# Three waits moved in a two-layer attention and expert kernel: the block list before a context shift, an inverse deviation before three scatters, a turned copy before a second copy

**Profiler page.** How to read it: one execution, slowest core, us unless ns; L and a number is a source line. 1 busy time by engine, 2 the same in 40 slices (tenths; PEclk the granted TensorE clock), 3 DMA queues, 4 the chain that set the end, 5 groups by cost and what they waited for, 6 DMA issues and landing times.

```text
span 704.7 us, 15660 instructions
## 1 busy us (share of the span) xinstructions
PE 650.7 (92%) x5160; PEld 490.6 (70%) x5160; DVE 452.0 (64%) x1336; ACT 338.2 (48%) x738; POOL 382.2 (54%) x502
## 2 busy tenths in 40 slices
PE   7999999999999789999998699999999899999991
PEld 4566665665667669999996365556554699999990
DVE  3676788888877758887789568776664133334434
ACT  3444454454443244444666456766553354444440
POOL 5312265765756744556667566676645245545552
PEclk9999999999999779999999999999999999999996
DMA  6831102202210258888882310000002788888875
GB/s 182 236 65 11 9 19 30 36 18 32 34 27 24 57 175 251 255 261 256 261 262 76 93 32 26 24 31 28 27 24 61 248 278 271 254 266 270 278 228 167
DMA packets 102118, 91.34 MB, mean 130 GB/s; under 512 B 52952, under 2 KB 85848, under 8 KB 101720
## 3 DMA queue, kind: packets, MB, share of 16 engines
q1 hardware_dynamic: 88679, 70.25, 35.4%
q0 software_dynamic: 8640, 17.84, 7.2%
q10 hardware_dynamic: 4721, 2.27, 1.2%
HBM read 69.14 MB, written 22.72 MB: 130 GB/s over the span
## 4 chain that ended last, share of the span: by engine, by line
PE 70%; DVE 14%; ACT 4%; issue 4%; POOL 3%; DMA 3%; SPq 2%; POOLq 0%; DVEq 0%; ACTq 0%
PE pair L1540 39%; PE pair L1874 12%; PE pair L1543 8%; PE pair L1937 5%; DVE sm L1268 4%; DVE smax L1264 4%; PE pair L1665 2%; PE pair L1680 2%; DMA xr<-xs_sorted 1%; POOL y_tok L699 1%; DVE bns L1214 1%; POOL xs_sorted L625 1%; ACT L926 1%; POOL rstd L603 1%; PE pair L1605 1%
## 5 line engine op out<-in xcount | busy, mean ns | idle before, releaser
L699 POOL DMA_INDIRECT y_tok<-ysb,xr x142 | 138.6, 976 | 117.1 <-DVE ysb L1145 56.8
L625 POOL DMA_INDIRECT xs_sorted<-xa,slot_i x128 | 131.3, 1025 | 86.5 <-DVE slot_i L1051 51.2
L1540 PE MATMUL pair<-xT,w_all 128*128 128x256 f32 (+1 forms) x640 | 138.1, 360 | 0.0
L1540 PEld LDWEIGHTS pair<-xT,w_all 128*128 128x128 f32 x640 | 108.8, 195 | 9.5
L1874 PEld LDWEIGHTS pair<-w_all,hT 128*128 128x128 f32 x852 | 107.2, 193 | 4.8 <-issue 1.7
L1874 PE MATMUL pair<-w_all,hT 128*128 128x128 f32 x852 | 108.9, 277 | 1.2 <-DVE hT L1131 0.9
L876 ACT ACTIVATE hT<-pair,w_all 128x256 f32<-128x256 f32 (+1 forms) x160 | 62.3, 447 | 72.8 <-PE pair L1540 72.0
L1123 DVE COPY xT<-pair 128x256 f32<-128x256 f32 (+1 forms) x80 | 31.4, 393 | 90.0 <-PE pair L1543 86.2
L939 ACT ACTIVATE hS<-pair,w_sh 128x512 f32<-128x512 f32 x64 | 44.0, 687 | 56.0 <-PE pair L1540 55.3
L1540 PE MATMUL pair<-xeT_all,w_sh 128*128 128x512 f32 x128 | 68.5, 618 | 0.0
L1937 PE MATMUL pair<-hS,w_sh 128*128 128x512 f32 x128 | 65.9, 597 | 0.0
(11 more groups left out here) (222 smaller groups left out, 1084.6 us busy)
## 6 DMA issues: line engine op xcount, KB each, us to landing
w_all<-in_w SPq DMA_DIRECT2D x40, 578.0 KB, 4.6
w_all<-in_w SPq DMA_DIRECT2D x40, 450.0 KB, 4.2
xa<-y_tok SPq DMA_DIRECT2D x32, 256.0 KB, 4.2
xr<-xs_sorted SPq DMA_DIRECT2D x62, 130.0 KB
y_tok<-ysb,xr POOLq DMA_INDIRECT x142
xs_sorted<-xa,slot_i POOLq DMA_INDIRECT x128, 2.3
xs_sorted<-in_pads SPq DMA_DIRECT2D x12, 130.0 KB, 4.0
xs_sorted<-in_pads SPq DMA_DIRECT2D x18, 65.0 KB, 4.2
```

The costliest lines, as they stand in the source:

```text
L625: g.indirect_dma_start(xs_dram[l], bass.IndirectOffsetOnAxis(ap=slot_i[:, i:i + 1], axis=0), xa[:, GT * c + j // TOPK, j % TOPK, :], None)\
L699: g.indirect_dma_start(y_dram[l], bass.IndirectOffsetOnAxis(ap=xr[u % NXR][:, t, P:P + 1].bitcast(I32), axis=0), ysb[u % NYB][:, t, :], None)\
L1540: return mm(out_, l_, r_, start=True, stop=True)
```

**Timings so far.**

| | before |
|---|---|
| time, median of 3 runs | 708.91 us |
| profiled execution, its own time | 706.75 us |
| profiled execution, span of the records | 704.7 us |
| mean granted TensorE clock | 0.971 of full speed |
| TensorE busy (matmul) | 650.7 us, 92% |
| VectorE busy | 452.0 us, 64% |
| ScalarE busy | 338.2 us, 48% |
| GpSimd busy | 382.2 us, 54% |
| chain that ended last, by engine | PE 70%, DVE 14%, ACT 4%, issue 4%, POOL 3%, DMA 3% |

**Task.**

```python
x = x + L0_xattn(_layernorm(x), ctx, ...)     # softmax attention, 16 heads
x = x + L0_ffn(_layernorm(x), ...)            # top 2 of 8 experts, silu(g) * v
x = x + L1_xattn(_layernorm(x), ctx, ...)     # q and k softmaxed over each head's width
x = x + L1_ffn(_layernorm(x), ...)            # shared experts + top 2 of 8, gelu

# L1_xattn: out = q + (q @ kv) / sum(q * sum(k)),  kv = k^T v;  then out @ Wp.T + bp
# L1_ffn:   gates = xf @ rW + rb;  top_k;  softmax of the two;  sum of w * y
```

**Change tried.** On VectorE, `list_rows(0)`, which turns the list's sums into the integers that the sync queue reads, now stands ahead of `context_shift(4)` instead of behind it. On GpSimd, in the first turn of the second attention's loop (u of 1), the second norm's inverse deviation is computed ahead of the first three scatters of unit 0 instead of behind them. On ScalarE, in the same turn, the copy of the turned attention output (`oT`) stands ahead of `second_copy(0)` and `norm_input(1, 2)` instead of after the next two gelu calls. No work is added or taken away.

```diff
@@ GpSimd, attention1 @@
                     if live(u - 1):
                         gate_exp(1, u - 1)
+                        if u == 1:
+                            inverse_std(1, 1, "lne", u)
                         scatter(1, u - 1, 0, 3)
-                    if live(u):
+                    if live(u) and u > 1:
                         inverse_std(1, 1, "lne", u)
@@ ScalarE, attention1 @@
                     gelu(u, 6)
+                    if u == 1:
+                        turned("oT_done1", oT4, "oT_ready1", turn_bank("out", u), u)
                     if live(u - 1):
                         second_copy(u - 1)
...
                     gelu(u, 10)
-                    if live(u):
+                    if live(u) and u > 1:
                         turned("oT_done1", oT4, "oT_ready1", turn_bank("out", u), u)
@@ VectorE, attention0 @@
                 list_halves(0)
                 context_shift(3)
                 list_slots(0)
+                list_rows(0)
                 context_shift(4)
-                list_rows(0)
                 dve.wait_ge(S("bv_done"), 2)
```

**Predicted.** It took TensorE's nearly gapless chain of waits as the bound: 708.9 less 5.4 (second attention) and 0.8 (list) gives 702.7; with 0.4 us allowed for later turns, 703.1 us, 8 chances in 10 between 701.4 and 705.6.

**Outcome.** Change in run time: -1.1%.

| | before | after |
|---|---|---|
| time, median of 5 runs | 709.67 us (708.78 to 712.58) | 702.14 us (698.5 to 703.86) |
| ratio to the kernel before, 95% interval | 1 | 0.989 (0.9862 to 0.9917) |
| profiled execution, its own time | 706.75 us | 698.5 us |
| profiled execution, span | 704.7 us | 696.5 us |
| mean granted TensorE clock | 0.971 | 0.981 |

The changed kernel is faster by 7.8 us (1.1% of 709.67; 5.9 to 9.8 by the interval).

A forecast was written before the change was run, and what follows sets the result against it.

The forecast's parts named there:

- The turned copy, forecast at 1.9 us: Second attention: project matmuls, which waited 1.89 us for the turned copy, now follow their fill, saving 1.9 us.
- The inverse deviation ahead of the scatters, forecast at 3.5 us: Second attention: VectorE's 4.36 us and TensorE's 3.48 us idle for the inverse deviation vanish; the smaller counts, 3.5 us.
- What later turns absorb, allowed at 0.4 us: Allowance of 0.4 us taken off the summed gain for what turns after the changed one absorb.
- busy about 15.5 us of a 20.9 us turn: Second attention: GpSimd has slack in each turn, so it catches up and scatters move little against before.
- 5.4 less 0.4: Second attention's turned copy and inverse deviation together, 5.4 us, less the 0.4 us allowed for later turns.
- The list, forecast at 0.8 us out of 3.8: First block list: integers come 3.8 us sooner, but little stays; gain put at 0.8 us, between 0 and 1.6.
- the way to slower that the prediction named: GpSimd paces next turns, taking back 5.4 us; earlier weight loads delay landing and mark some 2 us: 711; slower 0.02.

**Why the prediction was right.**

The prediction was 703.1 us, 5.8 us less than 708.9; the kernel took 702.14 us, in the range of 701.4 to 705.6, and the ratio says 7.8 us less (5.9 to 9.8). The main cause of the gain is that TensorE no longer waits in the first turn of the second attention: 1.89 us for a turned copy and 3.48 us for normed rows. The work from unit 1's values matmuls to the third turn's expert rows takes 37.5 us in all six traces that have both edits of the second attention and nothing else changed there, and 43.3 us in all three with neither.

**The turned copy, forecast at 1.9 us.** Right. With this edit alone that stretch shrank by 1.97 us and the kernel took 706.62 us, 3.1 us less than before (1.8 to 4.3). That the 3.48 us wait behind it stayed at 3.48 us shows that the whole chain behind the project matmuls moved up with it.

**The inverse deviation ahead of the scatters, forecast at 3.5 us.** Right in mechanism and near in size: alone it shortened the stretch by 3.16 us and the kernel by 4.2 us (2.6 to 5.8). The scatters, which now stand behind it, delayed nothing in that turn: the first began 13.2 us after unit 1's values matmuls, and 14.2 us before the change.

**What later turns absorb, allowed at 0.4 us.** Mis-sized, and the prediction lacked a term that nearly cancels it. It held that GpSimd, "busy about 15.5 us of a 20.9 us turn", catches up (the profile has 13.7 us busy; 15.5 only with the short gaps between scatters). It did, but a turn late. GpSimd came to the gates' exponent late one turn on; VectorE waited 2.12 us and TensorE 1.07 us, and 1.29 us was given back there. With the exponent moved ahead of two scatters the stretch was 1.27 us shorter, which shows that this was the cause. Against it stands the clock: in the kernel before, the 3.48 us wait was followed by 3.5 us at a granted clock of 0.56, and the steps behind it took 3.82 us; without the wait the clock stayed at 1.00 and they took 2.60 us. So the account of both edits in the traces is 5.80 us in the turn itself, 1.22 us by the clock behind it, 1.29 us given back: 5.73 us. The prediction had 5.4 less 0.4; that this comes so near is in part luck, since the 1.29 us and the 1.22 us nearly cancel and neither was priced. From the third turn on a turn takes 20.90 us as before.

**The clock is also why the parts do not add.** 1.97 and 3.16 us make 5.13 and both together 5.73. With the deviation's edit alone the clock fell behind the 1.89 us wait that was left (0.57 over the next 4 us), and with the turned copy's alone behind the 3.48 us wait; only with both waits gone did it not fall. The numbers come out: both together win the 1.22 us of the clock, and give back 0.6 us more one turn on than the two alone do.

**The list, forecast at 0.8 us out of 3.8.** The forecast that most of it would not stay was right, and so was what holds it. In the first pair of traces VectorE's first row copy stayed (11.98 and 11.84 us behind the list's matmuls) and the first expert matmuls moved by 1.5 us, with 1.6 forecast. The fourth block's rows wait until the last sorted rows have landed. With the late list GpSimd waited 3.66 to 4.56 us for that landing in five traces, with the early one 2.32 to 3.36 us in seven and 3.92 us in an eighth, and with the late list and two of the four weight loads (450 KB each) taken out from beside the scatters 2.60 us. So the weight loads slow the scatters' landing, and the early list helps by having them done sooner: in the last 2 us up to the mark the DMA engines were 0.95 busy before and 0.20 after. The mark came 13.8 us behind the list's matmuls in the mean of five traces with the early list, and 15.2 in five without, so the way to slower that the prediction named, earlier weight loads that delay the landing by 2 us, did not come. The Trainium skill, page "DMA: Bandwidth & Descriptors", section "Queues, rings and completion order", says that each DMA engine takes turns between the queues that have work for it; the shorter landing agrees. The fifth block's rows were turned 1.2 us sooner on average (18.8 us behind the list's matmuls in five traces with the early list, 20.0 in five without).

What the prediction did not see is that the early list makes TensorE wait at another place. It turned three blocks' rows, ran the first matmuls of two, and in three of five traces then waited 1.7 to 1.9 us for the fourth's rows; behind that wait the clock fell to about 0.6 over the next 4 us, and in one of them eight matmuls took 1.92 us and not 1.06. In the other two traces that wait was 0.3 and 0.6 us and the clock did not fall. Up to unit 1's values matmuls the mean saving is 0.2 us (133.65 against 133.87 in five traces each), while single traces lie up to 2.6 us apart. The times say 1.6 us for the list alone (0 to 3.2). On top of the other two edits the list made 1.8 us (0.5 to 3.1) between the means of 17 runs with it and 12 without (701.6 and 703.4 us), and these runs have a higher mean clock with it (0.975 and 0.971). The traces fit: from 10 to 25 us behind the list's matmuls the granted clock is 0.77 to 0.89 in all five traces without the early list, and in the five with it 0.77, 0.77, 0.89, 1.00 and 1.00. So the list is worth something, at most about 3 us, the forecast 0.8 us lies in that range, and most of it goes with the clock, which the prediction did not price (at equal clock 0.2 us of the 1.8 are left, by the estimate below). Its size stays open; the whole 3.8 us are excluded.

**Not settled.** In the times the edits look 1 to 3 us better than their traces: 7.8 to 9.1 us for the whole change against some 6 us. About half of the intervals reach 2 us or more to each side, and the time up to the first list, which no edit touches, varied by 5.9 us between profiles. Part of the rest goes with the clock. Within the runs of one kernel the time rises by 0.26 us for each us at half clock (2 x (1 - mean granted clock) x span; one common line through all runs on record). The kernel before spent 45 us so in the mean of 51 runs (710.1 us), the changed one 35 us in 17 (701.6 us). Of the 8.5 us between them some 2.6 go with the clock and 5.9 are left; worked out in the same way the deviation alone gives 3.2 us, the turned copy alone 2.5, both together 5.7 and the list alone 0.4, each an estimate good to about 1 us. Only one fall of the clock, the one behind the 3.48 us wait, was traced to the change; why the others are fewer is not shown.

**No better version was found.** Moving the exponent and the fifth block's rows took 2 us out of their two stretches in the trace, and the time was 701.19 us beside 700.93 us for the changed kernel. The three kernels with the exponent moved took 701.0 us in the mean of 17 runs, the changed one 701.6; at equal clock, by the estimate above, they would be 1.2 us faster, as the 1.27 us of the stretch have it. Waits were removed; a faster kernel is not shown.

**What to carry to other kernels.**

Where an engine runs a fixed order, look in its first turn for long waits behind work that nobody needs yet: here two reorderings without any new work were worth 5.7 us, and the profile priced them well, because the wait of the engine on the critical path, not the larger one of the engine before it, was counted. Before pricing an earlier start, ask for the next wait that does not move: a list 3.8 us sooner moved the fifth block by about 1 us, since another engine's last transfer held the fourth block. And look one turn further at the engine that was given the extra duty; when single runs scatter by more than the effect, compare a stretch between two fixed instructions instead of the whole span.

**What the runs showed of the hardware.**

- A TensorE wait of 3.48 us was followed by a fall to half clock in all four traces that had it (in the kernel before 0.56 of full speed from 402.0 to 405.5 us), and a wait of 1.7 to 1.9 us by half clock in some traces only: the same 1.89 us wait was followed by 1.00 in the kernel before and by 0.57 in the kernel with the deviation alone. The Trainium skill, page "TensorE: Matmul & The Clock Gate", Part 1, says that the cold stretch of one kernel varies from run to run; these traces agree.
- The last scatters landed 1.1 to 2 us sooner with two 450 KB weight loads fewer beside them (2.60 us of waiting against 3.66 to 4.56), and moving a 450 KB load from ahead of a row load to behind it brought the rows about 1 us sooner after the mark (3.6 to 4.0 us against 4.8 to 5.2).
- The time up to the first list differed by 5.9 us between profiles of kernels with the same work there (244.67 to 250.57), while a stretch of 37.52 us in the second attention repeated within 0.02 us in six profiles. Within one kernel's runs the time went with the mean granted clock, by 0.26 us for each us at half clock.
